# A graph layer's id rows: first 16 stored by themselves, later ids and attributes asked for behind the first broadcasts

## Chip, cores and metric

The kernel runs on 1 core of one Trainium2 chip. The metric is the time of one execution on the device, in microseconds; lower is better.

## What is computed

One message-passing layer over 3125 nodes with 16 features and 103125 edges, sorted by destination:

```python
h = relu(layernorm(x))                       # (3125, 16)
h = h @ W_node.T
rf = edge_attr_64 @ W_review.T               # (103125, 64) -> (103125, 16)
m = (h[src] + rf) * edge_weight1
out = x + segment_sum(m, dst, 3125)
```

Both projections are linear, so the kernel sums attributes and gathered node rows per destination first (80 columns: 64 of the attributes, 16 of h) and projects the sums once at the end.

## The kernel before

The edges are cut into 51 chunks (NC) of 2048 (two id rows of 1024), which go round in 4 buffers (ROUND); chunk j of round i has buffer j. The first round stands in the program by itself, rounds 1 to 11 are a loop, and the last three chunks stand by themselves again; the last of them has only a third of the picks, since it overlaps the one before.

Of a chunk's 16 tiles of 128 edges, the node rows of 12 are picked by TensorE and those of 4 are fetched by GpSimd:

- **ids.** ACT and VectorE turn the source ids, 102 rows of 1024 (NR), into two rows of half floats, `lo16` (which partition, line 489) and `b16` (which block, line 565). They are stored to DRAM (`lo_dram`, `b_dram`, lines 338 to 342), and `spread` (line 321) broadcasts 1536 ids of a chunk to all 128 partitions of `lo_bc` with three DMAs. VectorE compares them with the partition's own number: `make_one_hot` (line 610).
- **picks.** TensorE multiplies the one-hots with the node table, kept in two halves `h_hi` and `h_lo`: `pick` (line 777), three picks of 16 matmuls for each chunk. VectorE reduces each pick into the chunk's rows `V`: `add_blocks` (line 629).
- **fetches.** GpSimd fetches four tiles of rows from `h_dram` by an indirect DMA each (line 449), with the ids of `src_now`, which SyncE stages for two chunks at a time: `stage_src` (line 309).
- **attributes.** SyncE loads the chunk's 512 KB into `V`: `load_attr` (line 280).
- **weights.** `stage_weights` (line 315) copies the edge weights of two chunks; ACT multiplies them into the place of each edge, 16 tiles for each chunk: `weigh` (line 510, `S`).
- **scatter and combine.** TensorE sums a chunk's 16 tiles into 4 blocks of 32 destinations (`scatter`, line 796), ACT copies these sums (`take_sums`, line 519), and TensorE places them into a window of the destinations (`combine`, line 813). In program order on TensorE the scatter of a chunk stands behind two picks of the next one, and its combine in the chunk after that; ACT copies the sums of a chunk behind the weighted tiles of the chunk two further on.

TensorE bridges the time between the transposes of the set-up and the first pick with 30 transposes of no use (line 775, the warm-up). SyncE's DMAs all go through one queue, in the order in which they are written: the source, destination and weight rows, the four attribute tiles of the first round, the stores of the id rows, the stores of h (which wait for `h_ready`), the first source list, the broadcast of chunk 0 and then `prefetch` (line 356), which for each chunk j of a round asks for the broadcast of chunk j + 1, for every second chunk the source list and weights, and from the second round on for the attributes. GpSimd's fetches wait for the stores of h (`h_stored`) and their source list.

Of the kernel before, what the change touches and what calls it, by code (L numbers as in the profile page):

```python
# [36 lines left out]
GRP = 4  # L37
BLOCK = GRP * P
HALVES = 2
# [30 lines left out]
def gnn_kernel(nc, x, src, dst, attr, weight, w_node, w_review, out):  # L70
# [12 lines left out]
    X_SPLIT = LO_ROWS // 16 * 16  # L83
    R_SPLIT = NR // 16 * 16
    EDGE = 96
    SKIP = OVER // BLOCK
    CLEAR = OVER - SKIP * BLOCK
    BLOCKS = -(-N // BANK)
# [2 lines left out]
    assert 1 < REST < ROUND and PER == 2 and SETS == 2 and RING == 2  # L91
    assert BULK <= X_SPLIT and N - TAIL <= 2 * P and TAIL <= FULL * ROUND * STEP - LEAD
    assert WHOLE + 1 == LO_ROWS and PART > 0 and (P - LO_ROWS) * PARTS >= BLK and X_SPLIT <= WHOLE
    assert SKIP == HALVES == QUADS - 1 and REST == QUADS and (NC - 1) * STEP > LAST_AT > (NC - 2) * STEP

    def by_node(a):
        return a[0:WHOLE * NODES_P, :].rearrange("(p n) d -> p (n d)", n=NODES_P)
# [8 lines left out]
    with ExitStack() as ctx:  # L106
# [6 lines left out]
        def sem(name):  # L113
            return ctx.enter_context(nc.semaphore(name))
# [79 lines left out]
        std_ready, var_ready = sem("std_ready"), sem("var_ready")  # L194
        h_ready, h_stored, parts_ready = sem("h_ready"), sem("h_stored"), sem("parts_ready")
        fifth_ready, lo_row_ready = sem("fifth_ready"), sem("lo_row_ready")
        lo_ready, b_ready, lo_stored = sem("lo_ready"), sem("b_ready"), sem("lo_stored")
        less_first_ready, first_turns, first_ready = sem("less_first_ready"), sem("first_turns"), sem("first_ready")
        dst_floats, w_turns, dst_turns = sem("dst_floats"), sem("w_turns"), sem("dst_turns")
        src_floats, src_turns, src_table_ready = sem("src_floats"), sem("src_turns"), sem("src_table_ready")  # L200
# [52 lines left out]
        def edge_start(i, j):  # L253

            if isinstance(i, int):
                return min((i * ROUND + j) * CHUNK, E - CHUNK)
            return i * (ROUND * CHUNK) + j * CHUNK
# [22 lines left out]
        def load_attr(eng, j, t0, t1, first, done):  # L280

            eng.dma_start(V[:, j, t0:t1, 0:F],  # L282
                          attr[bass.ds(first + t0 * P, (t1 - t0) * P), :].rearrange("(t p) f -> p t f", p=P)
                          ).then_inc(done, 16)

        def is_last(i, j):

            return isinstance(i, int) and i == FULL and j == REST - 1
# [13 lines left out]
        def _(sp):  # L302
# [18 lines left out]
            def spread(i, j):  # L321

                skipped = quads(i, j)[0] * BLOCK
                first = i * (ROUND * CHUNK) + j * CHUNK + skipped
                n = PICKED - skipped
                for p0, p1 in ((0, X_SPLIT), (X_SPLIT, LO_ROWS)):
                    sp.dma_start(lo_bc[p0:p1, j, skipped:PICKED],
                                 lo_dram.rearrange("s e -> (s e)")[bass.ds(first, n)].rearrange(
                                     "(o e) -> o e", o=1).to_broadcast([p1 - p0, n])).then_inc(lo_loaded[j], 16)
                sp.dma_start(lo_bc[LO_ROWS:P, j, skipped:PICKED],  # L330
                             b_dram.rearrange("s e -> (s e)")[bass.ds(first, n)].rearrange(
                                 "(o e) -> o e", o=1).to_broadcast([P - LO_ROWS, n])).then_inc(lo_loaded[j], 16)

            for j in range(ROUND):
                load_attr(sp, j, 0, TILES, edge_start(0, j), attr_loaded[j])

            sp.wait_ge(lo_ready, 1)
            sp.dma_start(lo_dram[0:R_SPLIT], lo16[0:R_SPLIT, :]).then_inc(lo_stored, 16)  # L338
            sp.dma_start(lo_dram[R_SPLIT:NR], lo16[R_SPLIT:NR, :]).then_inc(lo_stored, 16)
            sp.wait_ge(b_ready, 1)  # L340
            sp.dma_start(b_dram[0:R_SPLIT], b16[0:R_SPLIT, :]).then_inc(lo_stored, 16)
            sp.dma_start(b_dram[R_SPLIT:NR], b16[R_SPLIT:NR, :]).then_inc(lo_stored, 16)

            sp.wait_ge(h_ready, 1)
            h_rows = hs[:, :, :].rearrange("p n d -> p (n d)")
            sp.dma_start(by_node(h_dram)[0:X_SPLIT], h_rows[0:X_SPLIT]).then_inc(h_stored, 16)
# [1 line left out]
            sp.dma_start(last_nodes(h_dram), h_rows[WHOLE:LO_ROWS, 0:PART * H]).then_inc(h_stored, 16)  # L350
            sp.wait_ge(src_table_ready, 1)
            stage_src(0, 0, PER)
            sp.wait_ge(lo_stored, 64)
            spread(0, 0)

            def prefetch(i, n):
                first_round = isinstance(i, int) and i == 0
                for j in range(n):
                    u = j // PER
                    some = min(PER, n - u * PER)  # L360
                    if j % PER == 0 and not (first_round and j == 0):
                        for k in range(u * PER, u * PER + PER):
                            wait(sp, rows_fetched[k], i * (16 * GRP))
                        stage_src(i, u, some)
                    if exists(i, j + 1):
                        ahead = at(i, j + 1)
                        wait(sp, onehot_ready[ahead[1]], ahead[0])
                        spread(*ahead)
                    if j % PER == 0:
                        if first_round and j == 0:  # L370
                            sp.wait_ge(w_table_ready, HALVES)
                            sp.wait_ge(repeats_cleared, 1)
                        for k in range(u * PER, u * PER + PER):
                            wait(sp, S_ready[k], i)
                        stage_weights(i, u, some)
                    if not first_round:
                        sp.wait_ge(scattered[j], i)
                        load_attr(sp, j, SKIP * GRP if is_last(i, j) else 0, TILES, edge_start(i, j), attr_loaded[j])

            def load_tail():  # L380
                for n, (n0, n1) in enumerate(TAILS):
# [539 lines left out]
```

## Time and profile before

| | us |
|---|---|
| median of 3 runs | 307.13 (306.75 to 308.0) |
| the profiled execution's own time | 306.81 |
| its span on the core | 305.1 |
| TensorE busy | 283.9 (93%) |
| VectorE busy | 247.8 (81%) |
| ACT busy | 223.0 (73%) |
| GpSimd busy | 212.3 (70%) |

The span is the time from the first to the last record of the core; 1.7 us of the execution lie outside it. All times in the rows below count from the span's start. A row of the chain says from when and for how long a piece of work was the one that the end hung on. A DMA's row in the queue of SyncE (SPq) is the time of its issue, not of its transfer.

### The profile page before, as it was taken

Reading aid. Unit: us, or ns where it says so; the run is one execution under the profiler, and the core shown is the slowest. Engines: PE = TensorE matmul, PEld = TensorE weight load, DVE = VectorE, ACT = ScalarE, POOL = GpSimd, SP = SyncE. Lnnn points to the kernel's source line nnn. Section 1 sums busy time; section 2 is a strip of 40 time slices with the busy share of each in tenths; the row PEclk is TensorE's granted clock in tenths of the full one; section 3 lists DMA queues with packets and bytes.
Section 4 is the critical chain, followed back from the end, with each engine's and each line's share of the span. In section 5 each row is a group of like instructions: output and inputs, shape, how many; then the busy total and the mean of one; then the engine's idle time right before and its main releaser. Section 6 shows DMA issues by size and latency. Waiting matters only on the chain.

```text
span 305.1 us, 11870 instructions
## 1 busy us (share of the span) xinstructions
PE 283.9 (93%) x4407; PEld 267.1 (88%) x4407; DVE 247.8 (81%) x377; ACT 223.0 (73%) x872; POOL 212.3 (70%) x225
## 2 busy tenths in 40 slices
PE   0757999999999999999999999999999999999992
PEld 0647999999999999999999999999999999999982
DVE  5706999988889888989889898889889898888831
ACT  3736997878787877878787887878787887878400
POOL 7027777777777777777778777777777777777700
PEclk9997999999999999999999999999999999999995
DMA  7987557799668968878697678769669867955001
GB/s 187 242 218 173 122 138 182 159 225 199 173 150 182 227 152 181 194 203 186 149 214 181 160 171 216 163 148 223 171 139 196 224 153 166 214 150 107 11 3 32
DMA packets 128008, 50.99 MB, mean 167 GB/s; under 512 B 117338, under 2 KB 121082, under 8 KB 127992
## 3 DMA queue, kind: packets, MB, share of 16 engines
q1 hardware_dynamic: 121314, 48.89, 66.3%
q0 software_dynamic: 6528, 1.68, 5.5%
q10 hardware_dynamic: 150, 0.20, 0.3%
q8 instruction: 10, 0.16, 0.2%
q14 instruction: 6, 0.05, 0.1%
HBM read 49.41 MB, written 0.82 MB: 165 GB/s over the span
## 4 chain that ended last, share of the span: by engine, by line
PE 87%; SPq 5%; DVE 3%; DMA 2%; issue 1%; DVEq 0%
PE picked L791 36%; PE picked L792 34%; PE block_sums L808 11%; PE acc L822 4%; SPq L282 3%; DVE V L634 1%; PE small L851 1%; DMA lo_bc<-b_dram 1%; DVE one_hot L617 1%; DMA b_dram<-b 1%; SPq L338 1%; SPq L276 0%; SPq L275 0%; PE block_sums L858 0%; DVE agg L608 0%
## 5 line engine op out<-in xcount | busy, mean ns | idle before, releaser
L449 POOL DMA_INDIRECT V<-h_dram,src_now x204 | 206.9, 1014 | 75.8 <-issue 57.9
L516 ACT ACTIVATE S<-hit,w_now 128x32 f32<-128x32 f16 x808 | 200.9, 337 | 46.3 <-DVE hit L626 37.8
L791 PE MATMUL picked<-h_hi,one_hot 128*128 128x208 f16 x1208 | 221.6, 254 | 5.5 <-DVE one_hot L617 5.5
L792 PE MATMUL picked<-h_lo,one_hot 128*128 128x208 f16 x1208 | 221.0, 254 | 0.0
L634 DVE TENSOR_REDUCE V<-picked 128x64 f32<-128x832 f32 x151 | 154.2, 1021 | 34.0 <-PE picked L792 28.4
L791 PEld LDWEIGHTS picked<-h_hi,one_hot 128*128 128x128 f16 x1208 | 118.6, 98 | 12.3 <-issue 5.3
L792 PEld LDWEIGHTS picked<-h_lo,one_hot 128*128 128x128 f16 x1208 | 118.8, 98 | 0.2
L617 DVE TENSOR_SCALAR one_hot<-lo_bc,lo_id 128x1536 f16<-128x1536 f16 (+1 forms) x102 | 62.0, 609 | 8.2 <-DMA lo_bc<-b_dram 8.2
L808 PE MATMUL block_sums<-V,S 128*32 128x80 f32 x1616 | 38.8, 236 | 0.1
L808 PEld LDWEIGHTS block_sums<-V,S 128*32 128x32 f32 x1616 | 29.2, 109 | 8.2 <-issue 8.2
L526 ACT COPY sums<-block_sums 128x80 f32<-128x80 f32 (+1 forms) x51 | 11.5, 225 | 18.2 <-PE block_sums L808 18.0
L626 DVE TENSOR_TENSOR hit<-window,dst 128x512 f16<-128x512 f16 x51 | 21.2, 417 | 0.0
L822 PE MATMUL acc<-placed,sums 128*80 128x128 f32 (+1 forms) x102 | 19.9, 277 | 0.2 <-DVE agg L608 0.2
L822 PEld LDWEIGHTS acc<-placed,sums 128*80 128x80 f32 (+1 forms) x102 | 12.3, 151 | 0.5 <-issue 0.4
L608 DVE TENSOR_TENSOR agg<-agg,acc 80x314 f32 (+2 forms) x13 | 6.0, 461 | 6.1 <-PE acc L822 6.1
L643 DVE TENSOR_TENSOR placed<-place,first_at 128x256 f32<-128x256 f32 (+1 forms) x26 | 10.6, 410 | 0.0
L753 PE MATMUL picked<-ident,spare 102*128 102x102 f32 x4 | 0.9, 384 | 9.9 <-ACT spare L490 9.9
L753 PEld LDWEIGHTS picked<-ident,spare 102*128 102x128 f32 x4 | 0.6, 217 | 9.9 <-issue 9.9
L775 PE MATMUL picked<-ident 128*128 128x128 f32 x30 | 5.1, 350 | 0.0
L775 PEld LDWEIGHTS picked<-ident 128*128 128x128 f32 x30 | 5.0, 192 | 0.0
L851 PE MATMUL small<-w_cat_t,agg 80*32 80x16 f32 (+1 forms) x208 | 3.6, 209 | 0.8 <-issue 0.8
L851 PEld LDWEIGHTS small<-w_cat_t,agg 80*32 80x32 f32 (+1 forms) x208 | 3.4, 146 | 1.1 <-issue 1.1
(76 smaller groups left out, 42.4 us busy)
## 6 DMA issues: line engine op xcount, KB each, us to landing
V<-in_edge_attr_dram SPq DMA_DIRECT2D x50, 512.0 KB
lo_bc<-lo_dram SPq DMA_DIRECT2D x50, 336.0 KB
V<-h_dram,src_now POOLq DMA_INDIRECT x204
lo_bc<-lo_dram SPq DMA_DIRECT2D x50, 27.0 KB
lo_bc<-b_dram SPq DMA_DIRECT2D x50, 21.0 KB
src_now<-src_t SPq DMA_DIRECT2D x25, 4.0 KB
w_now<-w_t SPq DMA_DIRECT2D x25, 16.0 KB
src_row<-in_src_dram SPq DMA_DIRECT2D x1, 384.0 KB
```

The lines of the kernel that those rows point to most:

```text
L449: pool.indirect_dma_start(V[:, j, QUADS * GRP + g, F:G], None, h_dram, bass.IndirectOffsetOnAxis(src_now[:, j, g:g + 1], 0)).then_inc(rows ...
L516: last = nc.scalar.activation(S[:, j, t, :], hit[:, j, :, t], ACT.Copy, scale=w_now[:, j, t:t + 1])
L526: nc.scalar.copy(sums[p0:P, j % RING, :], block_sums[j % RING][p0:P, 0:G]).then_inc(sums_ready[j], 1)
L617: made = nc.vector.tensor_scalar(one_hot[:, j % RING, k, e0:PICKED], lo_bc[:, j, e0:PICKED], lo_id[:, k:k + 1], None, ALU.is_equal)
L626: nc.vector.tensor_tensor(hit[:, j, :, :], window[:, :, :], tiles.to_broadcast([P, W, TILES]), ALU.is_equal).then_inc(hit_ready[j], 1)
L634: nc.vector.tensor_reduce(V[:, j, c * GRP:(c + 1) * GRP, F:G], picked(j, c).rearrange("p g (b d) -> p g d b", b=BLK), AX.X, ALU.max).then_ ...
L643: nc.vector.tensor_tensor(placed[:, u * PER:u * PER + n, :], place[:, 0:n, :], here.to_broadcast([P, n, WIN]), ALU.is_equal).then_inc(plac ...
L775: nc.tensor.transpose(picked_banks[0][:, 0, 0:P], ident[:, :], ident[:, :])
L791: nc.tensor.matmul(picked(j, c)[:, g, :], edges, h_hi[:, k, :], start=(k == 0), stop=False)
L792: last = nc.tensor.matmul(picked(j, c)[:, g, :], edges, h_lo[:, k, :], start=False, stop=(k == PARTS - 1))
L808: last = nc.tensor.matmul(block_sums[j % RING][c * W:(c + 1) * W, 0:G], S[:, j, t, :], V[:, j, t, :], start=(g == 0), stop=(g == GRP - 1), ...
L822: nc.tensor.matmul(acc[0:G, first:first + WIN], sums[p0:P, j % RING, :], placed[p0:P, j, :], start=(j == 0), stop=(j == n - 1), skip_group ...
```

## The change

In the start of SyncE's program the four attribute tiles are taken out of the front. The first 16 of the 102 id rows, which serve chunks 0 to 7, are stored by themselves (semaphore `first_stored`), and the broadcast of chunk 0 follows as soon as they have landed, ahead of the stores of h. The broadcast of chunk 1 follows the first source list, then the other 86 rows of each id array. In `prefetch` the first round now asks for its attributes as every other round does, behind the broadcast and weights of its step; the broadcast of chunk 4 waits until all id rows have landed.

```diff
-            for j in range(ROUND):
-                load_attr(sp, j, 0, TILES, edge_start(0, j), attr_loaded[j])
-
             sp.wait_ge(lo_ready, 1)
-            sp.dma_start(lo_dram[0:R_SPLIT], lo16[0:R_SPLIT, :]).then_inc(lo_stored, 16)
-            sp.dma_start(lo_dram[R_SPLIT:NR], lo16[R_SPLIT:NR, :]).then_inc(lo_stored, 16)
+            sp.dma_start(lo_dram[0:R_FIRST], lo16[0:R_FIRST, :]).then_inc(first_stored, 16)
             sp.wait_ge(b_ready, 1)
-            sp.dma_start(b_dram[0:R_SPLIT], b16[0:R_SPLIT, :]).then_inc(lo_stored, 16)
-            sp.dma_start(b_dram[R_SPLIT:NR], b16[R_SPLIT:NR, :]).then_inc(lo_stored, 16)
+            sp.dma_start(b_dram[0:R_FIRST], b16[0:R_FIRST, :]).then_inc(first_stored, 16)
+            sp.wait_ge(first_stored, 32)
+            spread(0, 0)
             sp.wait_ge(h_ready, 1)
...
             stage_src(0, 0, PER)
-            sp.wait_ge(lo_stored, 64)
-            spread(0, 0)
+            spread(0, 1)
+            sp.dma_start(lo_dram[R_FIRST:R_SPLIT], lo16[R_FIRST:R_SPLIT, :]).then_inc(lo_stored, 16)
+            sp.dma_start(lo_dram[R_SPLIT:NR], lo16[R_SPLIT:NR, :]).then_inc(lo_stored, 16)
+            sp.dma_start(b_dram[R_FIRST:R_SPLIT], b16[R_FIRST:R_SPLIT, :]).then_inc(lo_stored, 16)
+            sp.dma_start(b_dram[R_SPLIT:NR], b16[R_SPLIT:NR, :]).then_inc(lo_stored, 16)
...
-                    if exists(i, j + 1):
+                    if exists(i, j + 1) and not (first_round and j == 0):
                         ahead = at(i, j + 1)
+                        if first_round and j == ROUND - 1:
+                            sp.wait_ge(lo_stored, 64)
                         wait(sp, onehot_ready[ahead[1]], ahead[0])
                         spread(*ahead)
...
-                    if not first_round:
-                        sp.wait_ge(scattered[j], i)
-                        load_attr(sp, j, SKIP * GRP if is_last(i, j) else 0, TILES, edge_start(i, j), attr_loaded[j])
+                    wait(sp, scattered[j], i)
+                    load_attr(sp, j, SKIP * GRP if is_last(i, j) else 0, TILES, edge_start(i, j), attr_loaded[j])
```

How SyncE's instructions stood, from the attribute tiles (`V<-in_edge_attr_dram`) over the id rows' stores to the first broadcast (`lo_bc`):

```order
L282 DMA V<-in_edge_attr_dram 128x16x64 x4
L338 DMA lo_dram<-lo 96x1024 [waits lo_ready]
L339 DMA lo_dram<-lo 6x1024
L341 DMA b_dram<-b 96x1024 [waits b_ready]
L342 DMA b_dram<-b 6x1024
L348 DMA h_dram<-hs 112x416 [waits h_ready]
L349 DMA h_dram<-hs 8x416
L350 DMA h_dram<-hs 1x80
L311 DMA src_now<-src_t 128x8 [waits src_table_ready]
L327 DMA lo_bc<-lo_dram 112x1536 [waits lo_stored]
```

The same place with the change (the lines are one to eight higher):

```order
L336 DMA lo_dram<-lo 16x1024 [waits lo_ready]
L338 DMA b_dram<-b 16x1024 [waits b_ready]
L328 DMA lo_bc<-lo_dram 112x1536 [waits first_stored]
L328 DMA lo_bc<-lo_dram 9x1536
L331 DMA lo_bc<-b_dram 7x1536
L346 DMA h_dram<-hs 112x416 [waits h_ready]
L347 DMA h_dram<-hs 8x416
L348 DMA h_dram<-hs 1x80
L312 DMA src_now<-src_t 128x8 [waits src_table_ready]
```

The broadcast of chunk 0 now stands ahead of the stores of h, and nothing but the two small stores ahead of it.

What follows on SyncE, from the other id rows to the second weights (`w_now`; the three rows of each broadcast are lines 328 and 331):

```order
L352 DMA lo_dram<-lo 80x1024
L353 DMA lo_dram<-lo 6x1024
L354 DMA b_dram<-b 80x1024
L355 DMA b_dram<-b 6x1024
L318 DMA w_now<-w_t 128x32 [waits repeats_cleared,w_table_ready]
L283 DMA V<-in_edge_attr_dram 128x16x64
L328 DMA lo_bc<-lo_dram 112x1536
L328 DMA lo_bc<-lo_dram 9x1536
L331 DMA lo_bc<-b_dram 7x1536
L283 DMA V<-in_edge_attr_dram 128x16x64
L312 DMA src_now<-src_t 128x8
```

Two attribute tiles now stand between the first weights and the second source list; the second weights come one broadcast later.

## Rows read from the trace of the kernel before

**Rows 1.** The page: busy time by engine, the chain by engine, the fetches' group.

```profile
PE 283.9 (93%) x4407; PEld 267.1 (88%) x4407; DVE 247.8 (81%) x377; ACT 223.0 (73%) x872; POOL 212.3 (70%) x225
...
PE 87%; SPq 5%; DVE 3%; DMA 2%; issue 1%; DVEq 0%
...
L449 POOL DMA_INDIRECT V<-h_dram,src_now x204 | 206.9, 1014 | 75.8 <-issue 57.9
```

**Rows 2.** Chain that ended last, TensorE: start us, us, what; first and last chunks.

```profile
38.97 0.22 PE acc L822 x2
39.19 0.69 PE block_sums L808 x32
...
288.32 0.69 PE block_sums L808 x32
...
293.31 0.75 PE block_sums L808 x16
```

**Rows 3.** The same chain, at the start.

```profile
16.42 2.44 DMA b_dram<-b
18.88 0.33 SPq L327
...
22.89 1.16 DVE one_hot L617 x2
```

**Rows 4.** Timeline of the start: start us, us, engine, what [idle before <-releaser].

```profile
4.88 8.53 SPq L282 DMA_DIRECT2D V<-in_edge_attr_dram  x4
...
8.18 1.23 DVE L565 SCALAR_TENSOR_TENSOR b<-spare,src_row 102x1024 f16<-102x1024 f32 x1
...
12.42 0.38 DVE L580 TENSOR_SCALAR hs<-sq 121x416 f32<-121x416 f32 x1
...
14.03 5.10 PE L775 MATMUL picked<-ident 128*128 128x128 f32 x30
...
16.80 0.31 SPq L348 DMA_DIRECT2D h_dram<-hs  x1
...
20.47 1.14 POOL L449 DMA_INDIRECT V<-h_dram,src_now  x1 [13.89 <-DMA src_now<-src_t]
...
21.12 0.50 SPq L317 DMA_DIRECT2D w_now<-w_t  x1
...
24.19 0.31 PE L791 MATMUL picked<-h_hi,one_hot 128*128 128x208 f16 x1 [5.06 <-DVE one_hot L617]
...
25.39 11.70 ACT L516 ACTIVATE S<-hit,w_now 128x32 f32<-128x32 f16 x48 [7.59 <-DMA w_now<-w_t]
...
27.13 1.02 DVE L634 TENSOR_REDUCE V<-picked 128x64 f32<-128x832 f32 x1 [2.42 <-PE picked L792]
...
28.90 1.02 DVE L634 TENSOR_REDUCE V<-picked 128x64 f32<-128x832 f32 x1 [0.21 <-PE picked L792]
```

**Rows 5.** Timeline of GpSimd: first fetches of chunks 5, 6, 49; two later ones.

```profile
46.43 0.95 POOL L449 DMA_INDIRECT V<-h_dram,src_now  x1 [0.31 <-DMA src_now<-src_t]
...
51.44 1.10 POOL L449 DMA_INDIRECT V<-h_dram,src_now  x1 [0.30 <-issue]
...
272.64 1.15 POOL L449 DMA_INDIRECT V<-h_dram,src_now  x1 [0.31 <-issue]
...
279.40 0.95 POOL L449 DMA_INDIRECT V<-h_dram,src_now  x1 [0.30 <-issue]
...
288.31 0.95 POOL L449 DMA_INDIRECT V<-h_dram,src_now  x1 [0.30 <-issue]
```

**Rows 6.** Stretches: busy PE, PEld, DVE, ACT, POOL, clock, DMA share, GB/s.

```profile
5.00:13.00 8.00, 3.10 (x23) 2.72 (x24) 5.92 (x12) 4.78 (x8) 1.38 (x5) 1.00 1.11 245
...
26.00:27.00 1.00, 1.00 (x8) 0.87 (x7) 0.00 (x0) 1.00 (x5) 0.83 (x1) 0.50 0.89 206
```

**Rows 7.** Timeline of SyncE's queue: source list behind the fetch at 272.64.

```profile
276.41 0.49 SPq L311 DMA_DIRECT2D src_now<-src_t  x1
```

**Rows 8.** Timeline of VectorE: the one-hot beside that fetch.

```profile
273.07 0.61 DVE L617 TENSOR_SCALAR one_hot<-lo_bc,lo_id 128x1536 f16<-128x1536 f16 x1
```

More of the change, by code:

```diff
@@ L85, in gnn_kernel @@
     EDGE = 96
+    R_FIRST = 16
     SKIP = OVER // BLOCK
@@ L93, in gnn_kernel @@
     assert WHOLE + 1 == LO_ROWS and PART > 0 and (P - LO_ROWS) * PARTS >= BLK and X_SPLIT <= WHOLE
-    assert SKIP == HALVES == QUADS - 1 and REST == QUADS and (NC - 1) * STEP > LAST_AT > (NC - 2) * STEP
+    assert ROUND * ROWS_PER <= R_FIRST and SKIP == HALVES == QUADS - 1 and REST == QUADS and (NC - 1) * STEP > LAST_AT > (NC - 2) * STEP
     def by_node(a):
@@ L196, in gnn_kernel @@
         fifth_ready, lo_row_ready = sem("fifth_ready"), sem("lo_row_ready")
-        lo_ready, b_ready, lo_stored = sem("lo_ready"), sem("b_ready"), sem("lo_stored")
+        lo_ready, b_ready, lo_stored, first_stored = sem("lo_ready"), sem("b_ready"), sem("lo_stored"), sem("first_stored")
         less_first_ready, first_turns, first_ready = sem("less_first_ready"), sem("first_turns"), sem("first_ready")
```

## Prediction, made before the changed kernel was run

> **What bounds the kernel now.** I read the shares of the engines first, then the chain of work that ended last, then the timeline of the start, and last the pace of the one engine that the chain hardly names. TensorE is busy for 93% of the span and is 87% of the chain [rows 1]. From 39.19 us, the scatter of chunk 1, to 288.32 us, that of chunk 48, a chunk takes (288.32 - 39.19) / 47 = 5.30 us [rows 2]. In that stretch the chain runs through TensorE's matmuls alone, so nothing done to transfers there is worth anything. What is left is the start, and any engine that has to keep up with 5.30 us. GpSimd is such an engine: its 204 row fetches take 1.014 us each, with a gap of about 0.30 us behind each [rows 1], and they run from 20.47 us [rows 4] to 288.31 + 0.95 = 289.26 us [rows 5], 5.27 us a chunk, with almost no slack in the pace.
>
> The start reads as a chain through SyncE [rows 3, 4]. Its queue asks for four attribute tiles from 4.88 us on and is held in that for 8.53 us, though b16, the later of the two id rows, was made at 8.18 + 1.23 = 9.41 us. The stores of the id rows are seen landed at 18.86 us, the first broadcast is asked for at 18.88 us, VectorE makes the first one-hot at 22.89 us, and TensorE begins to pick at 24.19 us, 5.06 us after its warm-up ended (14.03 + 5.10 = 19.13 us). Behind that idle stretch the granted clock is 0.50, the lower of its two levels (1.2 GHz) [rows 6], and the sixteen matmuls of the first pick are slow with it.
>
> **The change part by part.**
>
> *First stores and first broadcast.* With the attribute tiles gone from the front, SyncE waits at lo16 and b16 and has issued the two 16-row stores by about 9.75 us (9.41 and one issue of 0.33 [rows 3]). How long such a store takes to be seen on an idle queue, no row shows. 2.44 us is the end of a store that had others ahead of it [rows 3], and 276.41 - 273.79 = 2.62 us is a landing under load [rows 5, 7]; from below, nothing beats its issue. I take 2.0 us, near the store's own row, because that one ran behind others: the wait ends at 11.7 us (range 9.75 to 12.4). The broadcast took 22.89 - 18.88 = 4.0 us from its first issue to the one-hot [rows 3]; that gives 15.7 us, and both halves of the one-hot (1.16 us [rows 3]) end by 16.9 us. The warm-up ends at 19.13 us, so the broadcast has 2.2 us in hand and TensorE's idle 5.06 us goes whole.
>
> *The clock.* Without that idle stretch nothing drops the clock ahead of the first pick. Now the first reduction starts 27.13 - 24.19 = 2.94 us after the first matmul [rows 4]. At full clock a pick matmul takes (5.30 - 0.69 - 0.22) / 48 = 0.0915 us (a chunk less its scatter and combine [rows 2]); sixteen take 1.46 us, and the last one's end some 0.16 us: 1.62 us, so 1.32 us are saved. The 0.21 us that VectorE waits ahead of the second reduction [rows 4] go too, since the second pick also began slow. From there VectorE's own chain of reductions and one-hots sets the pace up to about 36 us, and it moves as a block. TensorE's path gains 5.06 + 1.32 + 0.21 = 6.6 us.
>
> *The stores of h and GpSimd's start.* The stores of h were issued at 16.80 us [rows 4]. Now they stand behind the first broadcast, whose three issues end at 11.7 + 1.0 = 12.7 us, and wait for h itself, made at 12.42 + 0.38 = 12.80 us [rows 4]. They go out at 12.85 us, 3.95 us earlier; if the first stores are seen only at 12.4 us, 3.4 us earlier. The first source list still follows them at once, so GpSimd starts that much earlier too: I take 3.8 us (range 3.4 to 3.95), 20.47 - 3.8 = 16.7 us. Here is the term that cuts the gain: GpSimd gains 2.8 us less than TensorE.
>
> *What that costs at the end.* The last chunk has one third of the picks but all four fetches, so there the fetches come closest to their date. The last one ends its issue at 289.26 us [rows 5] and the last scatter starts at 293.31 us [rows 2], 4.05 us later. A landing takes 2.62 us under load [rows 5, 7], and from below it can't be under zero; the queue is quieter at the end, but the path is the same, so I take 2.4 us, near the row. The slack is then 1.65 us (1.4 to 4.05), and 2.8 - 1.65 = 1.15 us would be a new wait of TensorE ahead of its last scatter. Can GpSimd catch up on the way? A chunk whose fetches are undisturbed takes 51.44 - 46.43 = 5.01 us; from 51.44 to 279.40 us it is 227.96 / 43 = 5.30 us, TensorE's pace to the hundredth [rows 5]. The fetch that is long (1.15 against 0.95 us) is the one that overlaps VectorE's one-hot at 273.07 us [rows 5, 8]: GpSimd runs up against the one-hots and is held there. With four equal fetches in a chunk the pattern fits again one fetch later, 5.30 / 4 = 1.3 us, so I let a lag of 2.8 us settle at 2 x 1.3 = 2.6 us; behind the last full one-hots a few more fetches than before are short, some 0.2 us. The wait shrinks to 1.15 - 0.4 = 0.75 us. If the undisturbed pace held instead, GpSimd would win back 0.29 us in each chunk and the wait would vanish.
> The Trainium skill (SBUF — State Buffer, Who interferes with whom) says that VectorE in a two-port mode and GpSimd share one port pair under a lock, and that the loser blocks until the other's instruction is over; by that rule the lag stays and the saving is below 6 us. The long fetch agrees with it.
>
> *Attributes, later id rows, weights.* The four tiles now come behind the second broadcast, mixed with broadcasts 3 to 5. Their dates on a timeline of TensorE moved by 6.6 us: attribute tile 0 by the first scatter, a chunk ahead of the one at 39.19 us, so about 27 us; the second broadcast by 21.5 us, with its issue at about 14.5 us. Tight are the weights. ACT needs 11.70 us for 48 tiles before it copies the first sums [rows 4], and these are due at the first combine, 38.97 us [rows 2], then 32.4 us; so it must start by 20.4 us. The eleven issues from h's stores to the weights take about the 21.12 - 16.80 = 4.3 us that ten took [rows 4], so the weights are asked for at 17.1 us. They took 25.39 - 21.12 = 4.27 us before [rows 4], which would be 21.3 us, 0.9 us late; 2.62 us, the landing of rows 5 and 7, would be 19.8 us, in time. I take the middle, 20.5 us, and no loss.
> The second weights stand behind two attribute tiles, broadcasts 2 to 4 and the remaining id rows, by their shapes 2.6 MB from about 15.3 us on. At the 245 GB/s of the early attribute loads they land at 26 us, at 206 GB/s, a stretch with broadcasts and fetches, at 28 us [rows 6]; their date is 28.2 us (a third of the 11.70 us and a copy ahead of 32.4). The second source list, half a megabyte ahead of that, lands at 24 to 25.5 us, and GpSimd comes to it at 16.7 + 10.5 = 27.2 us. So I cost this part at nothing; its cover is these margins, and behind them the wait at the end, since up to 0.75 us that TensorE loses early it does not wait for at the end.
>
> *Added instructions.* Two more DMA issues of some 0.35 us on SyncE, counted in the times above; none on another engine.
>
> Sum: 6.6 - 0.75 = 5.85 us off the profiled execution's 306.81 us: 300.95 us. The median of the runs is 307.13 us, 0.32 us above it; the same saving gives 301.3 us.
>
> **The rivals.**
>
> *GpSimd catches up, or the landing at the end is short.* The full 6.6 us: 300.5 us. For it: a landing of 1.65 us at the end would do it alone. Against it: a pace of 5.30 us over 43 chunks.
>
> *The loads come too late.* The second weights or the first attribute tile land 1.5 to 5 us behind their date, and TensorE or ACT waits for them once in the first three chunks. With the queue at 150 GB/s the 2.6 MB end at 32.6 us, 4.4 us behind the date; 2.2 us of the saving stay, 305 us. At 190 GB/s it is 29 us, which leaves 5.8 us. For it: fetches and broadcasts pull the rate down. Against it: 206 GB/s has both in it [rows 6].
> The Trainium skill (DMA: Bandwidth & Descriptors, Rules for kernel authors) speaks for this rival: issue a load early and wait for it late, which the kernel does with its attributes now and the change gives up.
>
> *Slower.* The same place, further: the attribute tiles stand in SyncE's one queue ahead of the second weights and the second source list. To cost 6.6 + 1.5 us the second weights must land at 36.3 us or later, a rate under 2.6 MB / 21 us = 124 GB/s over the whole stretch; GpSimd would then wait for its list too. 309 us and more. Neither stretch of rows 6 is near that.
>
> *Nothing changes.* The small stores are seen so late (past 18.5 us) that the one-hot stays near 23 us. That would be 9 us for 64 KB, and no row has it: 307 us.
>
> **How the numbers follow.** Forecast, GpSimd's lag decides the end (saving 5.0 to 6.3 us): 0.55. Full 6.6 us: 0.2. Loads late, saving 1.6 to 5 us: 0.15. Nothing changes: 0.05. Slower: 0.05. A measurement of this kernel can tell about 0.5%, 1.5 us, from no change; so faster 0.9, same 0.05, slower 0.05. The range reaches from the full saving, with 0.6 us for the spread of the runs, 299.9 us, into the late loads as far as a saving of 3.2 us, 303.9 us.
>
> **What would show it.** Right: the first one-hot before 17 us; the first pick directly behind the warm-up, with clock 1.00; GpSimd's first fetch near 16.7 us; 5.30 us a chunk as before; and a wait of some 0.7 us ahead of the last scatter with the fetches as its cause. Wrong: TensorE idle in the first three chunks, above all ahead of the first combine with ACT as the releaser (late weights); a first fetch past 18 us; chunks longer than 5.30 us behind 60 us; or no wait at the end, which would mean that GpSimd does catch up.

## The result and the profile after

| | before | with the change |
|---|---|---|
| median, us | 307.53 of 4 runs (306.75 to 308.0) | 302.75 of 4 runs (301.68 to 304.75) |
| the profiled execution, us | 306.81 | 301.68 |
| its span, us | 305.1 | 300.0 |

The ratio of the times, with the change to before, is 0.986, 95% interval 0.983 to 0.9889: faster, by 1.1 to 1.7%. A second set of runs, beside the first experiments, gave 301.93 against 307.21 us, ratio 0.9837 (0.9802 to 0.9873). The prediction was 301.3 us, from 299.9 to 303.9.

The page of the changed kernel, the lines that answer to [rows 1]:

```profile
PE 282.4 (94%) x4407; PEld 266.2 (89%) x4407; DVE 247.8 (83%) x377; ACT 220.5 (74%) x872; POOL 212.5 (71%) x225
...
PE 87%; SPq 4%; DMA 3%; ACT 2%; DVE 2%; issue 1%; ACTq 0%; DVEq 0%
...
L451 POOL DMA_INDIRECT V<-h_dram,src_now x204 | 207.1, 1015 | 73.2 <-issue 59.5
```

The work is the same, and a fetch takes as long as it did. The timeline of the start answers to [rows 4]; lines 283 to 356 are SyncE's:

```profile
9.43 0.33 SPq L336 DMA_DIRECT2D lo_dram<-lo  x1
9.80 0.42 SPq L338 DMA_DIRECT2D b_dram<-b  x1
11.47 0.72 SPq L328 DMA_DIRECT2D lo_bc<-lo_dram  x2
...
12.98 0.32 SPq L346 DMA_DIRECT2D h_dram<-hs  x1
...
14.19 5.47 PE L777 MATMUL picked<-ident 128*128 128x128 f32 x30
...
14.89 1.15 DVE L619 TENSOR_SCALAR one_hot<-lo_bc,lo_id 128x1536 f16<-128x1536 f16 x2
...
16.64 1.14 POOL L451 DMA_INDIRECT V<-h_dram,src_now  x1 [10.07 <-DMA src_now<-src_t]
...
17.56 0.50 SPq L318 DMA_DIRECT2D w_now<-w_t  x1
...
19.50 0.25 PE L793 MATMUL picked<-h_hi,one_hot 128*128 128x208 f16 x1
...
20.07 7.84 ACT L518 ACTIVATE S<-hit,w_now 128x32 f32<-128x32 f16 x32 [2.10 <-DMA w_now<-w_t]
...
21.12 1.02 DVE L636 TENSOR_REDUCE V<-picked 128x64 f32<-128x832 f32 x1 [2.36 <-PE picked L794]
...
21.44 3.76 SPq L312 DMA_DIRECT2D src_now<-src_t  x1
...
26.61 0.49 SPq L318 DMA_DIRECT2D w_now<-w_t  x1
...
28.28 0.94 POOL L451 DMA_INDIRECT V<-h_dram,src_now  x1 [1.53 <-DMA src_now<-src_t]
...
29.92 3.97 ACT L518 ACTIVATE S<-hit,w_now 128x32 f32<-128x32 f16 x16 [2.00 <-DMA w_now<-w_t]
...
34.05 0.45 PE L824 MATMUL acc<-placed,sums 128*80 128x128 f32 x2 [1.36 <-ACT sums L528]
34.42 0.76 PE L810 MATMUL block_sums<-V,S 128*32 128x80 f32 x32
```

From the stretches (columns as in [rows 6]):

```profile
20.00:21.00 1.00, 1.00 (x14) 1.00 (x12) 0.00 (x0) 0.93 (x4) 0.69 (x2) 1.00 1.24 282
```

The first one-hot is there long before the warm-up ends, and the first pick follows the warm-up directly. The first reduction comes at 21.12 us, 6.01 us earlier than in [rows 4]. Then the other side shows. SyncE is held for 3.76 us in the issue of the second source list; GpSimd waits 1.53 us for that list, the second weights behind it come 2.00 us late for ACT, and TensorE waits 1.36 us for ACT at its first combine. So the scatter of chunk 1 starts at 34.42 us, where before a row of the same form has 39.12: of 6.01 us 4.70 are left. And 4.70 us it stays to the end (times of the last scatter: 293.31 in [rows 2], 288.61 here):

```profile
285.90 0.94 POOL L451 DMA_INDIRECT V<-h_dram,src_now  x1 [0.31 <-issue]
...
287.77 1.58 PE L810 MATMUL block_sums<-V,S 128*32 128x80 f32 x48
```

The scatter of 32 and that of 16 tiles run without a gap, as one group of 48; here nothing waits for the last fetch, which ended at 286.84 us, 1.77 us ahead of the 288.61. A second profile of the same kernel (**after_again**) came to the same end in another way. On record it was to show a wait of 1 to 2 us at the first combine again and none at the end; neither came. Timeline of its end:

```profile
286.39 0.95 POOL L451 DMA_INDIRECT V<-h_dram,src_now  x1 [0.30 <-issue]
...
288.96 0.75 PE L810 MATMUL block_sums<-V,S 128*32 128x80 f32 x16 [1.19 <-DMA V<-h_dram,src_now]
```

TensorE lost only 0.7 us there at the first combine, was 5.48 us ahead of before in mid-run (the scatter at 192.52 us against the same one at 198.00 before), and gave 1.19 us back waiting for the last fetch. Early or late, it lost about the same in these two profiles.

### The profile page after: what moved, and what is told of

Read it like the earlier page. It is cut to its first block, busy times and chain, and to the rows that moved or that the text cites. A ratio compares the mean times of both kernels' runs of the same rounds, so it can differ in the third digit from the quotient of the medians.

```text
span 300.0 us, 11873 instructions
## 1 busy us (share of the span) xinstructions
PE 282.4 (94%) x4407; PEld 266.2 (89%) x4407; DVE 247.8 (83%) x377; ACT 220.5 (74%) x872; POOL 212.5 (71%) x225
## 4 chain that ended last, share of the span: by engine, by line
PE 87%; SPq 4%; DMA 3%; ACT 2%; DVE 2%; issue 1%; ACTq 0%; DVEq 0%
PE picked L793 35%; PE picked L794 34%; PE block_sums L810 12%; PE acc L824 4%; DMA xs<-in_x_dram 1%; SPq L312 1%; ACT S L518 1%; SPq L328 1%; PE small L853 1%; DMA w_now<-w_t 1%; ACT lo L491 0%; SPq L283 0%; PE picked L755 0%; PE block_sums L860 0%; SPq L331 0%
```

## The experiments

Diffs are against the changed kernel, where nothing else is said. Each ratio is to the kernel before, measured beside it: 307.21 us for experiments 1 (attr_only) and 2, 307.23 us for split_only, 3 and 4, 307.63 us for two_front, weights_first and short_warm, 306.91 us for weights_ahead.

**1. Which part of the change brings the gain?** Each of its two parts alone. In *attr_only* all id rows are stored ahead of the first broadcast, and only the attributes are moved:

```diff
...
+            sp.dma_start(lo_dram[R_SPLIT:NR], lo16[R_SPLIT:NR, :]).then_inc(first_stored, 16)
...
+            sp.dma_start(b_dram[R_SPLIT:NR], b16[R_SPLIT:NR, :]).then_inc(first_stored, 16)
-            sp.wait_ge(first_stored, 32)
+            sp.wait_ge(first_stored, 64)
...
-                        if first_round and j == ROUND - 1:
-                            sp.wait_ge(lo_stored, 64)
```

> The changed kernel without the split: all 102 id rows are stored ahead of the first broadcast, the attributes stay behind. Theory that the attributes' place alone makes the gain: first one-hot near 17 us instead of 14.89, still ahead of the end of the warm-up at 19.5 us, TensorE starts its picks as in the changed kernel, GpSimd about 0.9 us later, span 299.3 to 300.6. Rival, the split is needed: the first one-hot ends past 19.5 us, TensorE idles and its clock falls, span 302 to 304.

In *split_only* the four attribute tiles stand in front again:

```diff
+            for j in range(ROUND):
+                load_attr(sp, j, 0, TILES, edge_start(0, j), attr_loaded[j])
             sp.wait_ge(lo_ready, 1)
...
+                    if first_round:
+                        continue
                     wait(sp, scattered[j], i)
```

> The change with one part undone: the 16-row stores and the early place of the first broadcast stay, but the four attribute tiles go back in front of them in SyncE's queue. Theory (the attributes in front are what held the id rows, since SyncE is held in their issues until about 13.4 us): the first stores go out no earlier than before, the small stores are seen at most 1 us earlier than the large ones, the first one-hot falls at 21 to 23 us, and the time is 305.5 to 307.2 us, a saving of 0 to 1.5 us. Rival (the split itself brings the gain, because a store of 16 rows lands much sooner than one of 102): first one-hot before 20 us and 304 us or less.

Measured: attr_only 301.9 us, ratio 0.9828 (0.9799 to 0.9858), the gain of the whole change; split_only 307.84 us, 1.0026 (1.0002 to 1.0051), no gain, if anything a loss. Timeline of split_only:

```profile
4.91 8.45 SPq L283 DMA_DIRECT2D V<-in_edge_attr_dram  x4
13.41 2.19 SPq L339 DMA_DIRECT2D lo_dram<-lo  x1
...
17.98 0.72 SPq L328 DMA_DIRECT2D lo_bc<-lo_dram  x2
...
23.08 1.39 POOL L456 DMA_INDIRECT V<-h_dram,src_now  x1 [16.50 <-DMA src_now<-src_t]
...
295.22 0.75 PE L815 MATMUL block_sums<-V,S 128*32 128x80 f32 x16 [1.08 <-DMA V<-h_dram,src_now]
```

From its list of TensorE's waits (waited for: us in total, times, longest):

```profile
PE acc L829 <- ACT sums L533: 1.4, 1, 1.4
```

The tiles hold SyncE until 13.4 us, whatever is stored behind them; the split moves the first broadcast from 18.88 [rows 3] to 17.98 us only. So the attributes were the whole of it, and the split brings nothing that can be measured. This run shows one thing more: its first reduction came 2.17 us earlier than before (24.96 us), and it was not faster. Two other engines start later in it. The first fetch comes 2.61 us later, since h is now stored behind the broadcast, and TensorE waits 1.08 us at the end for the last one. The first weights are asked for at 23.63 us, not 21.12 [rows 4], ACT's first weighted tile comes at 27.22 us, not 25.39, and TensorE waits 1.37 us for ACT at the first combine. Which of the two cost more, this run does not tell. In attr_only GpSimd's first fetch is 1.41 us later than with the change (18.05 us), and no wait for the last fetch shows at the end, TensorE having waited 1.82 us for ACT at the first combine: GpSimd's start alone does not decide.

**2. What do the late loads cost?** In *w1_early* the second weights are asked for right behind the first, in *w1_src1_early* the second source list too, right behind the first list:

```diff
             stage_src(0, 0, PER)
+            stage_src(0, 1, PER)
...
+                        if first_round and j == 0:
+                            stage_weights(i, 1, PER)
```

> The changed kernel with the second pair of weights asked for right behind the first, ahead of the attribute tiles. Theory A (late second weights cost 1.4 us at the first combine): ACT's 48 tiles run in one go from about 20.3 us, TensorE's wait ahead of the first combine falls under 0.3 us, span 298.4 to 299.0, runs some 1.2 us faster than the changed kernel's. Theory B (GpSimd's lag sets the end, as the prediction had it): the early wait goes but comes back ahead of the last scatter, span 299.8 to 300.2. Between them: GpSimd's slack of 1.77 us less its landing holds part of it.

> As the kernel with early second weights, and the second source list asked for right behind the first, so that GpSimd does not wait 1.53 us ahead of chunk 2. Theory A: span as with early weights alone, 298.4 to 299.0, GpSimd's last fetch some 1.3 us earlier and no use of it. Theory B: here the wait ahead of the last scatter goes, span 298.4 to 299.0 against 299.8 to 300.2 with early weights alone.

Measured: 302.33 us, 0.9835 (0.9798 to 0.9873), and 301.9 us, 0.9829 (0.98 to 0.9859): as the change itself. Theory A fell in both. Theory B had the wait at the end, but for w1_src1_early it too expected that wait gone and a span of 298.4 to 299.0 us; the wait stayed, and the span was 300.3. Ends of the two timelines:

```profile
290.38 0.75 PE L813 MATMUL block_sums<-V,S 128*32 128x80 f32 x16 [1.15 <-DMA V<-h_dram,src_now]
```

```profile
288.76 0.75 PE L814 MATMUL block_sums<-V,S 128*32 128x80 f32 x16 [1.21 <-DMA V<-h_dram,src_now]
```

In w1_src1_early the combine waits 0.3 us instead of 1.36, TensorE is 5.69 us ahead of before in mid-run, and waits 1.21 us at the end. Taking the early wait away turned it into a late one. GpSimd gains nothing by the early list: it waits for no list in w1_src1_early, and its last fetch ends at 287.12 us, against 286.84 with the change. (w1_early's profiled run took 303.61 us, over its median; the second list came later still there, and GpSimd waited 2.27 us for it.)

**3. Is it GpSimd's last fetch that sets the end?** *no_last_fetch* is w1_src1_early without the last chunk's four fetches (its last scatter uses old rows), *gpsimd_delay* adds work of no use on GpSimd:

```diff
+                    if is_last(i, j):
+                        continue
```

```diff
+                    if isinstance(i, int) and i == 0 and j == 1:
+                        nc.gpsimd.memset(waste[:, :], 0.0)
+                        nc.gpsimd.memset(more_waste[:, :], 0.0)
```

> Built on the change with the second weights and the second source list asked for early. Left out: the four row fetches of the very last chunk, whose scatter then uses rows left by an earlier chunk; GpSimd therefore ends a chunk (5.3 us) earlier, and nothing else is different. Theory (GpSimd's last fetch sets the end; the profile of the same kernel with all fetches shows 1.2 us of waiting for it in front of the last scatter): that wait is gone, the last scatter follows the reductions directly, and the time is 0.9 to 1.5 us under that of the kernel with all fetches: 300.4 to 301.0 us. Rival (TensorE's own path or VectorE's reductions set the end): no change, 301.7 to 302.1 us.

> The change with about 2.5 us of useless work (two memsets) on GpSimd between the fetches of the first and of the second chunk; its outputs are the same. Theory (GpSimd never catches up, so that its start decides the end): the delay stays to the end, in steps of one fetch pitch of 1.3 us, so the last fetch ends 1.3 to 2.6 us later, a wait of that much more shows in front of the last scatter, and the time is 303.0 to 304.5 us. Rival 1 (GpSimd catches up over 50 chunks at a free pace of 5.0 us a chunk): 301.5 to 302.3 us, as without the delay. Rival 2 (the delay starves TensorE in the second chunk, once): all of it shows there, and the end has no longer wait than without.

no_last_fetch: 300.82 us, 0.9808 (0.9773 to 0.9843), 1.1 us under w1_src1_early by the medians, as expected, though the intervals overlap. The scatter at its end runs without a gap:

```profile
287.87 1.58 PE L816 MATMUL block_sums<-V,S 128*32 128x80 f32 x48
```

(The profiled run, 301.90 us, is above the median; it lost 0.9 us to fetched rows that came late in the start.)

gpsimd_delay: 302.92 us, 0.9866 (0.9834 to 0.9898), just under the range expected: 1.0 us more than the second set of the change, but only 0.2 us more than the first. Its timeline shows that it did not test what it was made for:

```profile
21.39 0.78 POOL L452 MEMSET waste<- 128x800 f32 x1
21.65 1.64 DVE L623 TENSOR_SCALAR one_hot<-lo_bc,lo_id 128x1536 f16<-128x1536 f16 x1
...
289.18 0.75 PE L814 MATMUL block_sums<-V,S 128*32 128x80 f32 x16 [1.17 <-DMA V<-h_dram,src_now]
```

From its list of TensorE's waits:

```profile
PE picked L797 <- DVE one_hot L623: 1.5, 2, 1.3
```

The two memsets took 0.78 us each and not 1.25, and GpSimd then had no wait for its second list, so that it began chunk 2 at 28.37 us, as with the change (28.28 and 28.38). What the memsets held up was VectorE: the one-hot beside them took 1.64 us and not 0.61, and TensorE waited 1.28 us for it, once. The wait at the end is no longer than in after_again (1.17 against 1.19 us), as rival 2 had it. As a test of a late GpSimd the run is void.

**4. What keeps GpSimd at 5.30 us a chunk?** *onehot_halves* is w1_src1_early with every one-hot made in two halves:

```diff
+                mid = (e0 + PICKED) // 2
+                for e1, e2 in ((e0, mid), (mid, PICKED)):
```

> Built on the change with the second weights and the second source list asked for early; every one-hot of VectorE is made in two halves of its columns, so that each single instruction is half as long. Theory (a fetch is held up as long as the one-hot that it meets, and that keeps GpSimd at 5.30 us a chunk): with shorter instructions the long fetches get shorter (under 1.1 us), GpSimd runs under 5.30 us a chunk until it is ahead, the wait in front of the last scatter goes, and the time is 300.6 to 301.2 us. Rival (only the total time of the one-hots counts, or GpSimd is held by TensorE's pace in another way): 5.30 us a chunk stays and the end wait too, with 8 more VectorE instructions a chunk: 301.8 us to 303 us.

Measured: 301.03 us, 0.9803 (0.977 to 0.9836), 0.9 us under w1_src1_early by the medians, with intervals that overlap: the gain in time is not certain, that GpSimd runs free is plain in the trace. Timeline of GpSimd, first fetches of chunks 4 and 42 and of the last chunk's fourth, and the last scatters:

```profile
40.32 0.94 POOL L455 DMA_INDIRECT V<-h_dram,src_now  x1 [3.82 <-DMA src_now<-src_t]
...
233.61 0.94 POOL L455 DMA_INDIRECT V<-h_dram,src_now  x1 [0.30 <-issue]
...
278.82 1.02 POOL L455 DMA_INDIRECT V<-h_dram,src_now  x1 [0.30 <-issue]
...
288.11 1.58 PE L816 MATMUL block_sums<-V,S 128*32 128x80 f32 x48
```

Though GpSimd lost 3.82 us waiting for its third list, it then ran at (233.61 - 40.32) / 38 = 5.09 us a chunk, and its last fetch ended at 279.84 us, 7 us earlier than with the change. Groups by line from 60 to 260 us, of w1_src1_early and of onehot_halves (count, busy us, mean ns):

```profile
L455 POOL DMA_INDIRECT V<-h_dram,src_now x152 | 154.8, 1019 | 46.3 <-issue 45.4 <-DMA src_now<-src_t 0.9
...
L623 DVE TENSOR_SCALAR one_hot<-lo_bc,lo_id 128x1536 f16<-128x1536 f16 x76 | 46.4, 611 | 0.0
```

```profile
L455 POOL DMA_INDIRECT V<-h_dram,src_now x158 | 153.0, 968 | 48.1 <-issue 45.7 <-PE block_sums L816 2.1 <-DMA src_now<-src_t 0.3
...
L625 DVE TENSOR_SCALAR one_hot<-lo_bc,lo_id 128x768 f16<-128x768 f16 x152 | 58.7, 426 | 0.0
```

VectorE works longer on its one-hots, 58.7 against 46.4 us by these sums, in twice as many instructions, and a fetch is 51 ns shorter, four in a chunk 0.2 us: that is the step from 5.30 to 5.09. So it is the length of the single one-hot and not their sum that holds GpSimd. The Trainium skill (SBUF — State Buffer, Who interferes with whom) says that the loser of the shared port blocks for the whole of the other's instruction; the shorter fetches agree with it.

How firmly whole one-hots hold GpSimd shows in mid-run, at chunk 30: by how many us the combine (TensorE) and the first fetch (GpSimd) come earlier than before, where they start at 197.69 and 178.72 us. The difference is what GpSimd has lost on TensorE since before.

| profile | TensorE | GpSimd | difference | wait for the last fetch |
|---|---|---|---|---|
| after | 4.71 | 2.77 | 1.94 | none |
| attr_only | 4.48 | 1.99 | 2.49 | none |
| after_again | 5.48 | 2.29 | 3.19 | 1.19 |
| w1_src1_early | 5.69 | 2.51 | 3.18 | 1.21 |
| w1_early | 4.02 | 0.82 | 3.20 | 1.15 |
| two_front (experiment 5) | 3.07 | -0.12 | 3.19 | 1.14 |
| split_only | -0.90 | -4.09 | 3.19 | 1.08 |
| gpsimd_delay | 5.71 | 1.81 | 3.90, from chunk 46 on 3.20 | 1.17 |
| no_last_fetch | 4.62 | 2.13 | 2.49 | left out |
| onehot_halves | 4.38 | 6.48 | -2.10 | none |

With whole one-hots GpSimd falls into step with VectorE at one of a few distances and keeps it: 3.18 to 3.20 us in five profiles whose first fetches start up to 6.4 us apart. The two profiles of the change lie 1.25 us from each other, one fetch and its gap (0.95 + 0.30 us). The wait at the end goes with this distance: 1.08 to 1.21 us at 3.2, none at 1.94 and 2.49. What decides which distance a run falls into is not shown. The profiled run of no_last_fetch lies at 2.49, where attr_only has no wait with all its fetches, so its end without a gap shows little; its 1.1 us rest on the median.

**5. Can some attributes stay in front?** SyncE has nothing to do from 4.9 to 9.4 us. In *two_front* two tiles stand there:

```diff
+            for j in range(2):
+                load_attr(sp, j, 0, TILES, edge_start(0, j), attr_loaded[j])
             sp.wait_ge(lo_ready, 1)
...
+                    if first_round and j < 2:
+                        continue
```

> The change with the first two of the four attribute tiles back in front of the id rows, where SyncE stands idle from 4.9 to 9.4 us. Theory (the loads were costed wrongly at nothing: 1 MB less behind the second broadcast lets the second weights and the second source list land in time): first stores still at 9.4 to 9.8 us, first one-hot still at about 15 us, no wait of ACT for the second weights and none of TensorE at the first combine; but what TensorE gains there is taken back at the end by GpSimd's last fetch, as with the weights asked for early, so that the time is 301.2 to 302.0 us. Rival (the two tiles hold the stores of the id rows up): first stores past 11 us and 302.5 us or more.

Measured: 304.1 us, 0.989 (0.9864 to 0.9915); the theory fell, the rival held. Timeline:

```profile
4.90 4.98 SPq L283 DMA_DIRECT2D V<-in_edge_attr_dram  x2
9.92 1.99 SPq L339 DMA_DIRECT2D lo_dram<-lo  x1
...
14.31 0.72 SPq L328 DMA_DIRECT2D lo_bc<-lo_dram  x2
...
19.45 1.35 POOL L456 DMA_INDIRECT V<-h_dram,src_now  x1 [12.88 <-DMA src_now<-src_t]
...
23.67 11.70 ACT L523 ACTIVATE S<-hit,w_now 128x32 f32<-128x32 f16 x48 [5.51 <-DMA w_now<-w_t]
...
291.31 0.75 PE L815 MATMUL block_sums<-V,S 128*32 128x80 f32 x16 [1.14 <-DMA V<-h_dram,src_now]
```

From its list of TensorE's waits:

```profile
PE acc L829 <- ACT sums L533: 2.3, 1, 2.3
```

The issue of two tiles holds SyncE until 9.9 us and that of the first store for 2 us more. The first reduction is not later than with the change (20.89 us), but h, the first list and the first weights go out later. The second weights now come in time (ACT's 48 tiles run in one go), but the first are asked for at 19.97 us, not 17.56; ACT starts 3.6 us later, and TensorE waits 2.34 us for it at the first combine. GpSimd starts 2.8 us later, and TensorE waits 1.06 us for its rows ahead of the first scatter. The wait at the end is no longer than in after_again. So the 2.2 us are lost in the start: by the table above TensorE is 3.07 us ahead in mid-run, not 4.71 or 5.48.

**6. A better version.** *weights_first* is onehot_halves with two tiles in front and both weights right behind the second broadcast, *short_warm* the same with 10 warm-up matmuls instead of 30:

> All that the earlier runs point to, put together: the change, with one-hots in halves (so that GpSimd can catch up), the first two attribute tiles back in front, and both weights of the first round asked for right behind the second broadcast, ahead of the second source list and of the remaining id rows. Theory: GpSimd runs free and sets nothing at the end; ACT starts its S tiles 1 us earlier and goes through all of the first round without waiting, so TensorE has no wait at the first combine; against the one-hots in halves alone, 1.8 us of waiting at the first combine is gone: 299.0 to 300.2 us. Rival (the halves cost VectorE what they save, or the third weights come late instead): 300.7 to 301.5 us.

> The kernel with all of that (one-hots in halves, two attribute tiles in front, both weights behind the second broadcast), and the warm-up cut from 30 matmuls to 10, so that it ends at about 16.2 us, where the first one-hot is made. Theory (the clock rises by what TensorE does, and the picks warm it as well as the warm-up does): the first picks run at the lower clock until about 18.3 us and the first reduction comes 1 to 2.4 us earlier than behind 30 matmuls; VectorE and ACT then bound the first chunks, so 0.5 to 2 us remain: 297.5 to 299.7 us, at least 0.5 us under the same kernel with 30. Rival (a wait between two picks puts the clock off, or ACT's S tiles set the first combine anyway): same time as with 30 or up to 2 us more.

Measured: 302.32 us, 0.9844 (0.9811 to 0.9876), and 303.73 us, 0.9877 (0.9847 to 0.9906). Both missed their theory's range, and weights_first its rival's too. Both carry the two tiles in front, with the cost of experiment 5. With the halves GpSimd no longer sets the end (its last fetch ends at 279.76 us in weights_first), but it starts at 19.17 us, and TensorE waits 2.1 us for fetched rows in the start instead. short_warm could not show what it was made for: the first one-hot starts at 17.49 us and TensorE stands still before it. Its timeline and its stretches (columns as in [rows 6]):

```profile
19.04 0.25 PE L802 MATMUL picked<-h_hi,one_hot 128*128 128x208 f16 x1 [2.64 <-DVE one_hot L628]
...
30.31 1.03 PE L819 MATMUL block_sums<-V,S 128*32 128x80 f32 x32 [3.29 <-DMA V<-h_dram,src_now]
```

```profile
18.00:20.00 2.00, 0.96 (x11) 0.99 (x12) 1.56 (x5) 0.00 (x0) 1.03 (x1) 1.00 0.63 203
...
32.00:34.00 2.00, 2.00 (x13) 1.75 (x12) 0.00 (x0) 2.00 (x11) 1.39 (x3) 0.50 1.14 215
```

What a shorter warm-up does with the change alone stays open. Last, *weights_ahead*: onehot_halves without tiles in front, and the later weights ahead of their list and broadcast:

```diff
                     if j % PER == 0 and not first_round:
+                        for k in range(u * PER, u * PER + PER):
+                            wait(sp, S_ready[k], i)
+                        stage_weights(i, u, some)
                         for k in range(u * PER, u * PER + PER):
                             wait(sp, rows_fetched[k], i * (16 * GRP))
                         stage_src(i, u, some)
```

> The one-hots in halves on the change with both weights and the second source list early, and one thing more: in the later rounds the weights of a pair of chunks are asked for ahead of its source list and of the next broadcast, not behind them. In the kernel without this the third weights were asked for at 36.6 us, ACT waited 4.6 us for them and TensorE 1.8 us for ACT, the only long wait left on its path. Theory: they are now asked for at about 32.5 us and land by 37 us, so ACT waits about 1 us and TensorE not over 0.3 us; GpSimd gets its third list a little later and catches up again; the time is 1.0 to 1.8 us under that of the one-hots in halves: 299.2 to 300.2 us. Rival (the queue is so full there that the weights land at 40 us however early they are asked for, or the third list comes so late that fetched rows are missing): 300.7 to 302 us.

Measured: 301.07 us, 0.9812 (0.9783 to 0.984): no better than the halves alone, and in the rival's range. In its timeline ACT waits 1.61 us and not 4.6 for the third weights, and TensorE not at all for ACT:

```profile
38.07 3.99 ACT L520 ACTIVATE S<-hit,w_now 128x32 f32<-128x32 f16 x16 [1.61 <-DMA w_now<-w_t]
...
286.68 1.58 PE L814 MATMUL block_sums<-V,S 128*32 128x80 f32 x48
```

That run took 300.48 us. The wait of 4.6 us that this edit was made against came from a profiled run of 302.61 us, the longest of its six; three of the other five took 300.4 to 300.7 us. So it was likely that run's and not the kernel's, and the median had no such wait to lose. Of all runs, onehot_halves and weights_ahead have the lowest medians with all work done.

## Why the prediction was right, and where its terms were off

- **The start: right.** First stores, first broadcast and h went out within 0.5 us of the forecast; the first fetch was forecast for 16.7 us and came at 16.64. The one-hot ended at 16.04 us, not 16.9. The first reduction gained 6.01 us where idle time and clock were to give 5.06 + 1.32 = 6.38: the warm-up began 0.16 us later and took 5.47 us, not 5.10 [rows 4]. From the first pick to that reduction it is 21.12 - 19.50 = 1.62 us, as forecast. The granted clock is 1.00 there, its upper level (2.4 GHz), where [rows 6] has 0.50, as the stretch shown behind the timeline says.
- **Loads and weights costed at nothing: wrong.** The step weighed megabytes against a rate, and forecast the second weights for 26 to 28 us, due at 28.2. The rate nearly held: from 15.3 to 27 us 201 GB/s were moved, where 206 to 245 were assumed. But the weights were only asked for at 26.61, and used at 29.92 us, since SyncE was held for 3.76 us in the issue of a source list. The prediction took every issue at its short price, though its own [rows 4] show SyncE held for 8.53 us by four attribute tiles. This term cost TensorE 1.36 us, and GpSimd a wait of 1.53 us. The Trainium skill's rule to issue a DMA early and wait for it late (DMA: Bandwidth & Descriptors, Rules for kernel authors) had been put behind the rival of the late loads. Late loads did cost a wait; but two_front, which issues half of the tiles early, is 2.2 us slower, since in one queue they hold up the stores and the first weights.
- **GpSimd's lag at the end: the mechanism right, three terms mis-sized.** The wait for the last fetch is there in after_again and in five variants; in the first profile of the change the early loss stands in its place. The lag settled at 3.19 us in after_again (1.94 in the first profile), not 2.6. From the first fetch of chunk 49 to that of chunk 50 it took 5.52 us, before 5.01: half a us lost, where the forecast had 0.2 us won. Against that, the landing at the end took (288.96 - 287.34) = 1.6 us, not 2.4, so the slack of before was 2.4 us and not 1.65. The errors nearly cancel: forecast for the end 0.75 us, measured 1.19. The wait for the second list is not what kept GpSimd from its 3.8 us, since w1_src1_early, without that wait, kept no more.
- **The cover.** "Up to 0.75 us that TensorE loses early it does not wait for at the end": this held, and for more. In the first profile 1.36 us lost early left no wait at the end. The list of signs said that no wait at the end would mean that GpSimd catches up; that was misread. GpSimd does not catch up with one-hots in one piece, it was TensorE that had fallen back.
- **Sum.** Forecast 6.6 - 0.75 = 5.85 us; the profiled executions differ by 306.81 - 301.68 = 5.13 us: 6.0 for the start, less 1.3 up to the second scatter, and 0.4 behind the last scatter. The medians differ by 4.8 and, in the second set, 5.3 us. That the first profile came so near is in part luck: a loss that the sum had at nothing stood in the place of the one that it had.
- **The rivals.** "GpSimd catches up" is what the halves make of it, not the change; its price was 300.5 us, and the profiled run of weights_ahead, which has no long wait, took 300.48. "Loads too late" came true as a wait, in part. "Nothing changes" is the time of split_only, though for another reason than late small stores.

## What to carry over

Work out a moved start for every engine that must keep pace, not for the one on the chain alone: the one with the least slack can take back what another gains, and a wait removed early can come back at the end. A load that is put in front of a queue is paid by everything behind it in that queue, by its issue as well as its bytes; cost a queue by the time its issues are held. Where two engines hold each other up by the instruction, shorter instructions can free one of them, though there are more of them.

## What was not expected of the hardware

- An issue can be held for microseconds: the source list of 4 KB that [rows 7] issues in 0.49 us took 3.76 us to issue at 21.44 us, behind two attribute tiles and a broadcast.
- Twice as many one-hot instructions, a quarter more VectorE time on them by the sums, and GpSimd went from 5.30 to 5.09 us a chunk. The other way round, a one-hot beside two memsets of GpSimd took 1.64 us and not 0.61.
- In short_warm the granted clock was 1.00 behind a stillness of TensorE of 2.64 us, and 0.50 (1.2 GHz) soon after one of 3.29 us; before the change it was 0.50 behind 5.06 us [rows 4, 6].
